# Six places for the routed pair results, asked for early, and two tiles' additions put before the split of the last expert's results

## The chip, the cores and the metric

The kernel runs on the 8 cores of one Trainium2 chip, every core with the same program and its own rows of the input. The metric is the device time in microseconds of the slowest core. Cores 0 to 3 are one die, cores 4 to 7 the other.

## The reference

The computation is one "macaron" block on x of shape (2, 1024, 512): a routed feed-forward layer, attention, and the same feed-forward layer again, each on a layer-normalised copy of x and added back to it.

```python
x = x + 0.5 * ffn(layernorm(x))
x = x + attn(layernorm(x))
x = x + 0.5 * ffn(layernorm(x))

def ffn(h):                      # 8 experts, 2 per token, hidden size 352
    probs = softmax(h @ router_w.T)
    vals, idx = top_k(probs, 2)  # vals divided by their sum
    for e in experts:
        gate, up = split(h @ gate_up[e].T)
        acc += combine[:, e] * ((silu(gate) * up) @ down[e].T)

def attn(h):                     # 16 heads of 32, blocks of 128 keys
    q, k, v = split(h @ w_qkv.T)
    return blockwise_softmax(q @ k.T / sqrt(32)) @ v @ w_out.T + b_out
```

## The kernel before, in words

A core computes 256 of the 2048 output rows (two tiles of 128). Since its attention needs the keys and values of its whole sequence, it runs the first feed-forward layer on all 1024 rows of that sequence (8 tiles of 128, `x_sb[:, t, :]`), then attention for its 256 queries, then the second feed-forward layer on those 256 rows.

In the first layer the tokens of each expert are gathered, multiplied, and the results of experts 0 to 6 are scattered by GpSimd into `y_rows` in HBM, one row for each token's first and second choice. The results of the last expert (`OWN`, number 7) never go there: ScalarE and VectorE split them from PSUM into a high and a low part (`own_hi` L1042, `own_low` L1631), and TensorE spreads them over the 8 tiles with a matrix of zeros and ones (`is_row`, made by `mark_own` L1623; the matmuls are `own_rows` L2241, in the order 0, 1, 2, 3, 6, 7, 4, 5).

So each of the 8 tiles of x receives two additions on VectorE before it is normalised: `add_own(t)` (L1636, one instruction, from PSUM) and `combine(0, t)` (L1589 and L1591, two instructions, from a "pair": the tile's first-choice and second-choice rows, loaded back from `y_rows`, 512 KB). There are two places for pairs, `pair[:, t % 2]`; their later use is as the attention's probabilities, and ahead of that the short results of the experts pass through one of them. `load_pairs(0)` on the SyncE queue asks for tiles 0 to 5 (L666), for tile t from 2 on when tile t - 2 has been added (`pairs_added`). Between tiles 3 and 4 it asks for the weights of V (L638), and tiles 6 and 7 are asked for behind the 12 copies of the first queries (L763).

The order of VectorE between the first layer and attention is a list written by hand, `DVE_PARTS`: "own" is `add_own`, "pair" is `combine`, "var" and "rstd" are the statistics of two tiles, "hT2" the low part of a transposed tile, "Q", "K split", "V split" and "K" the low parts of queries, weights and keys. `combine` of tiles 0 and 1 stands ahead of the list, behind the three `own_low` (in `wide_finish`). Every engine works through its own list in order; what waits holds up all that stands behind it. ScalarE's list is `ACT_BETWEEN` and `ACT_PARTS`, TensorE's is `key_order` with the `own_rows` between.

Behind the queries and the last two pairs, the SyncE queue copies the rows that mark the key blocks over all heads of `kst` (L766), then the first half of the keys of four heads in 12 copies (`stack_keys(0, 0)`, L600). The first matmuls for the attention maxima (L2186) wait for all 12.

The high parts go through ScalarE (`gu_hi`, `hT_hi`, `outT_hi`, `kT_hi`), the low parts through VectorE; TensorE multiplies high by high, low by high and high by low (L1839).

Of the kernel before, what the change touches and what calls it, by code (L numbers as in the profile page):

```python
# [36 lines left out]
P = 128  # L37
# [4 lines left out]
CHOSEN = 2  # L42
# [71 lines left out]
def macaron_block(nc, x, w_gu, w_dn, w_router, w_attn, b_out, consts, key_blocks, h_rows, y_rows, out):  # L114
# [93 lines left out]
    def value_units(*ts):  # L208
# [15 lines left out]
        [("own", 0), ("own", 1), ("var", 0), ("rstd", 0), ("pair", 2), ("pair", 3)] + tiles(0, 1),  # L224
        [("own", 2), ("own", 3), ("var", 1), ("Q", 0), ("rstd", 1), ("K split",), ("own", 4), ("own", 5)] + tiles(2, 3),
        [("pair", 4), ("V split",), ("K", 0, 0), ("pair", 5), ("var", 2), ("Q", 1), ("rstd", 2), ("pair", 6), ("pair", 7)] + tiles(4, 5),
# [27 lines left out]
    with ExitStack() as ctx:  # L254
# [109 lines left out]
        with ExitStack() as att:  # L364
# [6 lines left out]
            qst = sb(att, "qst", [P, HEADS, QUERIES], F32R)  # L371
            kst = sb(att, "kst", [P, 2, HG, TOK], F32R)
# [32 lines left out]
        pair_in, pairs_added = [sem(f"pair_in{n}") for n in range(2)], sem("pairs_added")  # L405
# [225 lines left out]
        def _(sp):  # L631
# [19 lines left out]
            def load_pairs(m):  # L651
# [109 lines left out]
            for t in range(TT - PER, TT):  # L761
                sp.wait_ge(pairs_added, t - 1)
                sp.dma_start(pair[:, t % 2, :, :], y_rows.rearrange("(c t p) d -> t p c d", c=CHOSEN, p=P)[t]).then_inc(pair_in[t % 2], 16)  # L763
            wait_gu_split(sp, K_ITEM)
            sp.wait_ge(key_rows_ready, 1)
# [165 lines left out]
        def _(act):  # L931
# [298 lines left out]
        def _(dve):  # L1230
# [334 lines left out]
            def wide_finish(i, before):  # L1565
# [12 lines left out]
                if e == OWN:  # L1578
                    mark_own(2)
                    for b in blocks.plain[0][i - 2:i + 1]:  # L1580
                        own_low(b)
                    for t in range(PER):
                        combine(0, t)

            def combine(m, t):

                n = (0, TT)[m] + t
                dve.wait_ge(pair_in[t % 2], 16 * (n // 2 + 1))
                link(v.scalar_tensor_tensor(out=x_sb[:, t, :], in0=pair[:, t % 2, 0, :], scalar=pair_weight[:, t, 0:1],  # L1589
# [783 lines left out]
```

## Time and profile before

| what | value |
|---|---|
| time, median of 3 runs | 463.8 us (461.53, 463.8 and 495.76) |
| profiled execution, its own time | 462.03 us |
| its span on the slowest core (core 5), first to last instruction | 460.2 us |
| TensorE busy, share of the span | 89% |
| VectorE busy | 68% |
| ScalarE busy | 46% |
| GpSimd busy | 24% |
| DMA packets of the SyncE and ScalarE queues, share of 16 engines | 43.4% |

The profiled execution's own time lies 1.8 us above its span; the two belong together, and sums on the rows of the trace are made on 462.03 us. The stretch of the change runs from about 175 us (the first pairs are asked for) to about 228 us (the first matmul for the maxima). PE is TensorE, DVE VectorE, ACT ScalarE, POOL GpSimd, SP SyncE; "SPq" is SyncE's queue while it issues a DMA. In a timeline row stand start, duration, engine, line, operation, output and input, the number of instructions and, in brackets, how long the engine was idle before and what ended that.

### The profile page before, as it was taken

What the parts mean: (1) busy time and instruction counts of PE and PEld (TensorE: products, weight loads), DVE (VectorE), ACT (ScalarE), POOL (GpSimd) and SP (SyncE); (2) the same over time, 40 slices, a digit from 0 to 9 for tenths busy, and PEclk for the clock granted to TensorE, in tenths of its full rate; (3) what the DMA queues carried; (4) which work ended last, traced back from release to release, by engine and by line L of the source; (5) the groups of instructions that cost most, each with busy time, mean ns of one, the idle gap of its engine ahead of it and who ended that gap; (6) DMA issues with size and microseconds to landing.
All of it is one profiled execution on the core that took longest, in us unless ns stands there. A gap on an engine that the chain in (4) does not pass through costs nothing.

```text
span 460.2 us, 7991 instructions; the slowest of 8 cores (449.5 to 460.2 us)
## 1 busy us (share of the span) xinstructions
PE 410.9 (89%) x2931; PEld 320.7 (70%) x2931; DVE 312.6 (68%) x726; ACT 213.8 (46%) x350; POOL 110.8 (24%) x124
## 2 busy tenths in 40 slices
PE   3887999999999889999898799998988977799995
PEld 3576988988998778587676566665554666677862
DVE  3976557755753737999745377698998764567545
ACT  1734355655553636324421735437566143365730
POOL 0005043344336220000001024152345302033100
PEclk9897999999999989999999899999989999799999
DMA  7983345765765542536613722133860787489222
GB/s 211 339 219 100 131 140 208 255 188 174 240 216 175 206 147 95 180 117 155 115 47 99 173 62 62 44 70 80 255 194 1 204 264 204 49 259 281 88 65 96
DMA packets 23157, 71.43 MB, mean 155 GB/s; under 512 B 4879, under 2 KB 7439, under 8 KB 20546
## 3 DMA queue, kind: packets, MB, share of 16 engines
q1 hardware_dynamic: 18898, 59.11, 43.4%
q0 software_dynamic: 4208, 11.67, 9.3%
q8 instruction: 28, 0.46, 0.4%
q14 instruction: 23, 0.19, 0.2%
HBM read 53.91 MB, written 9.44 MB: 138 GB/s over the span
## 4 chain that ended last, share of the span: by engine, by line
PE 60%; DVE 16%; DMA 9%; issue 5%; SPq 5%; ACT 3%; POOL 1%; DVEq 0%; POOLq 0%; ACTq 0%
PE ps L1839 27%; PE ps L2004 8%; DMA rows<-h_rows,token_row 5%; PE ps L2214 4%; SPq L600 4%; PE ps L2057 3%; PE ps L2186 3%; PE ps L1935 3%; DVE block_max L1688 3%; DMA x_sb<-x 2%; PE ps L2226 2%; DVE gu_lo L1248 2%; DMA pair<-y_rows 1%; PE ps L2291 1%; PE ps L2194 1%
## 5 line engine op out<-in xcount | busy, mean ns | idle before, releaser
L1248 DVE TENSOR_TENSOR gu_lo<-gu_raw,gu_hi 128x704 fp32r<-128x704 f32 (+1 forms) x67 | 55.2, 854 | 27.8 <-ACT gu_hi L940 19.6
L813 POOL DMA_INDIRECT rows<-h_rows,token_row x31 | 35.7, 1152 | 102.0 <-DVE result_row L1388 93.6
L1688 DVE TENSOR_REDUCE block_max<-ps 128x4 f32<-128x512 f32 x64 | 42.2, 686 | 19.4 <-PE ps L2186 18.8
L940 ACT ACTIVATE gu_hi<-gu_raw 128x704 fp32r<-128x704 f32 (+1 forms) x68 | 49.7, 756 | 11.7 <-PE ps L2291 9.3
L1210 ACT ACTIVATE pair<-ps 128x1024 f32<-128x1024 f32 x32 | 32.6, 1022 | 22.9 <-PE ps L2226 22.8
L921 POOL TENSOR_TENSOR x_sb<-x_sb,block_weight 128x256 f32<-128x256 f32 x27 | 20.3, 750 | 76.6 <-DVE block_weight L1731 76.1
L1839 PE MATMUL ps<-rowsT_hi,gu_hi 128*128 128x288 f32 (+1 forms) x192 | 35.5, 308 | 2.2 <-issue 2.2
L823 POOL DMA_INDIRECT y_rows<-y_sb,result_row x20 | 21.2, 1059 | 65.7 <-ACT y_sb L1034 62.3
L1034 ACT ACTIVATE y_sb<-ps 128x512 f32<-128x512 f32 (+1 forms) x29 | 15.0, 521 | 44.7 <-PE ps L2057 22.9
L2004 PE MATMUL ps<-dn_hi,actsT 128*128 128x512 f32 (+3 forms) x102 | 35.8, 408 | 0.0
L1856 PE MATMUL ps<-const 128*128 128x128 f32 x194 | 28.4, 307 | 7.2 <-DVE counts L1648 7.2
L1839 PE MATMUL ps<-rowsT_lo,gu_hi 128*128 128x288 f32 (+1 forms) x192 | 34.5, 302 | 0.4 <-issue 0.4
L2186 PE MATMUL ps<-kst,qst 96*128 96x512 f32 x64 | 28.1, 464 | 6.9 <-DVE block_max L1688 3.6
L1839 PE MATMUL ps<-rowsT_hi,gu_lo 128*128 128x288 f32 (+1 forms) x192 | 33.8, 298 | 0.1
L1856 PEld LDWEIGHTS ps<-const 128*128 128x128 f32 x194 | 26.8, 219 | 7.5 <-DVE counts L1648 7.2
L1449 DVE TENSOR_TENSOR rowsT_lo<-ps,rowsT_hi 128x512 fp32r<-128x512 f32 (+1 forms) x32 | 18.8, 587 | 18.6 <-ACT rowsT_hi L994 18.3
L1839 PEld LDWEIGHTS ps<-rowsT_hi,gu_hi 128*128 128x128 f32 (+1 forms) x192 | 28.4, 185 | 3.5 <-issue 2.6
L1839 PEld LDWEIGHTS ps<-rowsT_lo,gu_hi 128*128 128x128 f32 (+1 forms) x192 | 28.6, 186 | 0.6 <-issue 0.6
L1839 PEld LDWEIGHTS ps<-rowsT_hi,gu_lo 128*128 128x128 f32 (+1 forms) x192 | 28.4, 184 | 0.2 <-issue 0.2
L2186 PEld LDWEIGHTS ps<-kst,qst 96*128 96x128 f32 x64 | 11.8, 188 | 20.7 <-DVE block_max L1688 13.9
L1935 PE MATMUL ps<-const,rows 128*128 128x128 f32 (+1 forms) x124 | 18.6, 274 | 8.5 <-DMA rows<-h_rows,token_row 7.7
L1467 DVE TENSOR_TENSOR acts<-silu,ps 128x288 f32<-128x288 f32 (+1 forms) x24 | 10.9, 453 | 21.4 <-PE ps L1839 12.9
(208 smaller groups left out, 879.0 us busy)
## 6 DMA issues: line engine op xcount, KB each, us to landing
gu_raw<-w_gu SPq DMA_DIRECT2D x14, 1408.0 KB
dn_raw<-w_dn SPq DMA_DIRECT2D x12, 768.0 KB
pair<-y_rows SPq DMA_DIRECT2D x10, 512.0 KB, 5.2
kst<-kT_hi SPq DMA_DIRECT2D x62, 64.0 KB, 2.0
gu_raw<-w_attn SPq DMA_DIRECT2D x3, 1024.0 KB
dn_more<-w_dn SPq DMA_DIRECT2D x4, 768.0 KB, 11.2
x_sb<-w_gu SPq DMA_DIRECT2D x2, 1408.0 KB, 9.1
x_sb<-x SPq DMA_DIRECT2D x4, 512.0 KB, 7.8
```

What stands on the lines that cost most here:

```text
L813: nc.gpsimd.indirect_dma_start(out=rows[0:rows_of_block, slot, :], out_offset=None, in_=h_rows, in_offset=bass.IndirectOffsetOnAxis(ap=tok ...
L823: nc.gpsimd.indirect_dma_start(out=y_rows, out_offset=bass.IndirectOffsetOnAxis(ap=result_row[:, e, k:k + 1], axis=0), in_=y_sb[:, slot, : ...
L921: nc.gpsimd.tensor_tensor(weight_total[:, g % 2, :], weight_total[:, g % 2, :], block_weight[:, step % 2, :], ALU.add).then_inc(totals_add ...
L940: nc.scalar.activation(gu_hi[:, j % 2, cols], gu_raw[place][:, cols], ACT.Copy).then_inc(gu_hi_done, 1)
L1210: nc.scalar.activation(probsT[:, step % 2, :, :].rearrange("p h q -> p (h q)"), ps[:, banks, :].rearrange("p b q -> p (b q)"), ACT.Exp, sc ...
L1248: v.tensor_tensor(gu_lo[:, j % 2, cols], gu_raw[raw_place(j)[0]][:, cols], gu_hi[:, j % 2, cols].bitcast(F32), ALU.subtract).then_inc(gu_l ...
L1688: v.tensor_reduce(block_max[:, q, half * HALF_BLOCKS:(half + 1) * HALF_BLOCKS, h], bank.rearrange("p (j k) -> p j k", k=P), AX.X, ALU.max) ...
L1839: mm = pe.matmul(to, lhs(c, a), rhs(c, b), start=n == 0, stop=n == len(parts) - 1)
L1856: pe.matmul(ps[:, bank, 0:P], ident, ident, start=True, stop=True)
L1935: mm = pe.transpose(rows_bank(b)[:, c * many:(c + 1) * many], rows[0:many, slot, c * P:(c + 1) * P], ident[0:many, 0:many])
L2004: mm = pe.matmul(ps[0:SHORT if k == 2 else P, Y_BANKS[k], :], wide_acts(actsT_lo if a else actsT_hi, c)[:, PLACE[k]], (dn_lo if b else dn_ ...
L2186: mm = pe.matmul(bank, qst[0:STACK, g * HG + h, q * P:(q + 1) * P], kst[0:STACK, g % 2, h, half * BANK:(half + 1) * BANK], start=True, sto ...
```

## The change

The pairs get six places in place of two: 0 and 1 as before, 2 and 3 in the second raw weight buffer `gu_raw[1]` (free once the last expert's weights are split), 4 and 5 in `pair_late`, which lies where heads 2 and 3 of the first key buffer `kst` will be. Tiles 0 to 3 take places 0 to 3 and are asked for at once; tiles 4 and 5 take places 0 and 1 when tiles 0 and 1 have been added; then come the weights of V; tiles 6 and 7 take places 4 and 5 when tiles 2 and 3 have been added and the last expert's results are full. Since `pair_late` lies in `kst`, SyncE waits for all 8 additions ahead of the copy of the key-block rows.

On VectorE, `combine` of tiles 0 and 1 moves ahead of the three `own_low`, tiles 2 and 3 take the place behind them, tiles 4 and 5 go from the middle of the list to the place of 2 and 3, and tiles 6 and 7 stay. ScalarE gets one wait more, ahead of the high part of the first transposed tile: the first four tiles must have been added.

```diff
     DVE_PARTS = [
-        [("own", 0), ("own", 1), ("var", 0), ("rstd", 0), ("pair", 2), ("pair", 3)] + tiles(0, 1),
+        [("own", 0), ("own", 1), ("var", 0), ("rstd", 0), ("pair", 4), ("pair", 5)] + tiles(0, 1),
         [("own", 2), ("own", 3), ("var", 1), ("Q", 0), ("rstd", 1), ("K split",), ("own", 4), ("own", 5)] + tiles(2, 3),
-        [("pair", 4), ("V split",), ("K", 0, 0), ("pair", 5), ("var", 2), ("Q", 1), ("rstd", 2), ("pair", 6), ("pair", 7)] + tiles(4, 5),
+        [("V split",), ("K", 0, 0), ("var", 2), ("Q", 1), ("rstd", 2), ("pair", 6), ("pair", 7)] + tiles(4, 5),
...
+        def pair_place(m, t):
+            return t if m == 0 and t < 4 else t - 2 if m == 0 and t >= 6 else t % 2
+        def pair_tile(m, t):
+            place = pair_place(m, t)
+            if place < 2:
+                return pair[:, place, :, :]
+            if place < 4:
+                return gu_raw[1][:, (place - 2) * CHOSEN * D:(place - 1) * CHOSEN * D].rearrange("p (c d) -> p c d", c=CHOSEN)
+            return pair_late[:, place - 4, :, :]
...
-                for t in range(TILES[m] - (PER if m == 0 else 0)):
-                    n = (0, TT)[m] + t
-                    if n >= 2:
-                        sp.wait_ge(pairs_added, n - 1)
-                    sp.dma_start(pair[:, t % 2, :, :], tiles[t]).then_inc(pair_in[t % 2], 16)
-                    if m == 0 and t == 3:
-                        load_gu(V_ITEM)
+                for t in range(TILES[m]):
+                    if m == 0 and t == 2:
+                        wait_gu_split(sp, OWN)
+                    elif m == 0 and t in (4, 5):
+                        sp.wait_ge(pairs_added, t - 3)
+                    elif m == 0 and t >= 6:
+                        if t == 6:
+                            load_gu(V_ITEM)
+                            sp.wait_ge(y_full, blocks.n[0, OWN, LAST[0]])
+                        sp.wait_ge(pairs_added, t - 3)
+                    elif m:
+                        sp.wait_ge(pairs_added, TT)
+                    sp.dma_start(pair_tile(m, t), tiles[t]).then_inc(pair_in[pair_sem(m, t)], 16)
...
             stack_queries(0)
-            for t in range(TT - PER, TT):
-                sp.wait_ge(pairs_added, t - 1)
-                sp.dma_start(pair[:, t % 2, :, :], y_rows...[t]).then_inc(pair_in[t % 2], 16)
             wait_gu_split(sp, K_ITEM)
+            sp.wait_ge(pairs_added, TT)
             sp.wait_ge(key_rows_ready, 1)
             sp.dma_start(rows_of[:, 1:, :], ...)
...
                 if u[0] == "hT2":
+                    if u[1] == 0:
+                        act.wait_ge(pairs_added, 2 * PER)
...
                     mark_own(2)
+                    for t in range(PER):
+                        combine(0, t)
                     for b in blocks.plain[0][i - 2:i + 1]:
                         own_low(b)
-                    for t in range(PER):
+                    for t in range(PER, 2 * PER):
                         combine(0, t)
```

The next two pieces are VectorE's order at the end of the last expert, first before, then with the change. `is_row<-` is `mark_own`, `gu_lo<-ps` is `own_low`, the two lines with `pair_weight` are one `combine`, and the line with `own_weight` is `add_own`.

```order
L1623 TENSOR_TENSOR is_row<-shifted,const 128x1024 [waits up_full,rows_full]
L1631 TENSOR_TENSOR gu_lo<-ps,gu_hi 32x2x256 [waits y_copied]
L1631 TENSOR_TENSOR gu_lo<-ps,gu_hi 128x512 [waits y_copied] x2
L1589 SCALAR_TENSOR_TENSOR x_sb<-pair,pair_weight,x_sb 128x512 [waits pair_in0]
L1591 SCALAR_TENSOR_TENSOR x_sb<-pair,pair_weight,x_sb 128x512 [waits dve_step]
L1589 SCALAR_TENSOR_TENSOR x_sb<-pair,pair_weight,x_sb 128x512 [waits pair_in1,pairs_added]
L1591 SCALAR_TENSOR_TENSOR x_sb<-pair,pair_weight,x_sb 128x512 [waits dve_step]
L1636 SCALAR_TENSOR_TENSOR x_sb<-ps,own_weight,x_sb 128x512 [waits own_full,pairs_added]
```

With the change (the lines of the file have moved by 31):

```order
L1654 TENSOR_TENSOR is_row<-shifted,const 128x1024 [waits up_full,rows_full]
L1620 SCALAR_TENSOR_TENSOR x_sb<-pair,pair_weight,x_sb 128x512 [waits pair_in0]
L1622 SCALAR_TENSOR_TENSOR x_sb<-pair,pair_weight,x_sb 128x512 [waits dve_step]
L1620 SCALAR_TENSOR_TENSOR x_sb<-pair,pair_weight,x_sb 128x512 [waits pair_in1,pairs_added]
L1622 SCALAR_TENSOR_TENSOR x_sb<-pair,pair_weight,x_sb 128x512 [waits dve_step]
L1662 TENSOR_TENSOR gu_lo<-ps,gu_hi 32x2x256 [waits y_copied,pairs_added]
L1662 TENSOR_TENSOR gu_lo<-ps,gu_hi 128x512 [waits y_copied] x2
L1620 SCALAR_TENSOR_TENSOR x_sb<-gu_raw,pair_weight,x_sb 128x512 [waits pair_in2]
L1622 SCALAR_TENSOR_TENSOR x_sb<-gu_raw,pair_weight,x_sb 128x512 [waits dve_step]
L1620 SCALAR_TENSOR_TENSOR x_sb<-gu_raw,pair_weight,x_sb 128x512 [waits pair_in3,pairs_added]
L1622 SCALAR_TENSOR_TENSOR x_sb<-gu_raw,pair_weight,x_sb 128x512 [waits dve_step]
L1667 SCALAR_TENSOR_TENSOR x_sb<-ps,own_weight,x_sb 128x512 [waits own_full,pairs_added]
```

Two combines, four instructions, now stand between `mark_own` and `own_low`; between `own_low` and the first `add_own` there are four as before, of the next two tiles.

The second place is the SyncE queue from the pairs to the first copies of the keys, before and then with the change. `qst<-outT_hi` is the first of the 12 copies of queries (the other 11 are left out here), `kst<-kst` the copy of the key-block rows, `kst<-kT_hi` the first of the 12 copies of keys.

```order
L666 DMA pair<-y_rows 128x2x512 [waits short_out1,short_out0,filled,y_out1,y_out0]
L666 DMA pair<-y_rows 128x2x512
L666 DMA pair<-y_rows 128x2x512 [waits pairs_added] x2
L638 DMA gu_raw<-w_attn 128x2048 [waits gu_lo_done]
L666 DMA pair<-y_rows 128x2x512 [waits pairs_added] x2
L754 DMA qst<-outT_hi 32x2x256 [waits query_drained,own_full]
...
L763 DMA pair<-y_rows 128x2x512 [waits pairs_added] x2
L766 DMA kst<-kst 16x7x1024 [waits key_rows_ready,gu_lo_done]
L600 DMA kst<-kT_hi 32x512 [waits unit_drained]
```

With the change:

```order
L696 DMA pair<-y_rows 128x2x512 [waits short_out1,short_out0,filled,y_out1,y_out0]
L696 DMA pair<-y_rows 128x2x512
L696 DMA gu_raw<-y_rows 128x2x512 [waits gu_lo_done]
L696 DMA gu_raw<-y_rows 128x2x512
L696 DMA pair<-y_rows 128x2x512 [waits pairs_added] x2
L661 DMA gu_raw<-w_attn 128x2048 [waits gu_lo_done]
L696 DMA pair_late<-y_rows 128x2x512 [waits pairs_added,y_full]
L696 DMA pair_late<-y_rows 128x2x512 [waits pairs_added]
L782 DMA qst<-outT_hi 32x2x256 [waits query_drained,own_full]
...
L792 DMA kst<-kst 16x7x1024 [waits key_rows_ready,pairs_added,gu_lo_done]
L603 DMA kst<-kT_hi 32x512 [waits unit_drained]
```

All eight loads of pairs now stand ahead of the queries, and `kst<-kst` has a wait for `pairs_added` of its own.

The third place is VectorE's order from the low part of the V weights to the last pair, before and then with the change; `kT_lo` is the first half of the first keys, `outT_lo` the second unit of queries, the seven `ln`, `stats` and `moments` lines are the statistics of tiles 4 and 5 (of the five steps of "rstd" only the first stands here).

```order
L1248 TENSOR_TENSOR gu_lo<-gu_raw,gu_hi 128x512 [waits gu_hi_done] x3
L1672 TENSOR_TENSOR kT_lo<-ps,kT_hi 128x512 [waits unit_hi]
L1589 SCALAR_TENSOR_TENSOR x_sb<-pair,pair_weight,x_sb 128x512 [waits pair_in1,x_added]
L1591 SCALAR_TENSOR_TENSOR x_sb<-pair,pair_weight,x_sb 128x512 [waits dve_step]
L1274 BN_STATS stats<-x_sb 128x6 [waits x_added,pairs_added]
...
L1672 TENSOR_TENSOR outT_lo<-ps,outT_hi 128x512 [waits query_hi]
L1285 RECIPROCAL ln<-ln 128x2 [waits std_ready]
...
L1589 SCALAR_TENSOR_TENSOR x_sb<-pair,pair_weight,x_sb 128x512 [waits pair_in0]
```

With the change:

```order
L1276 TENSOR_TENSOR gu_lo<-gu_raw,gu_hi 128x512 [waits gu_hi_done] x4
L1703 TENSOR_TENSOR kT_lo<-ps,kT_hi 128x512 [waits unit_hi]
L1302 BN_STATS stats<-x_sb 128x6 [waits x_added]
...
L1703 TENSOR_TENSOR outT_lo<-ps,outT_hi 128x512 [waits query_hi]
L1313 RECIPROCAL ln<-ln 128x2 [waits std_ready]
...
L1620 SCALAR_TENSOR_TENSOR x_sb<-pair_late,pair_weight,x_sb 128x512 [waits pair_in2]
L1622 SCALAR_TENSOR_TENSOR x_sb<-pair_late,pair_weight,x_sb 128x512 [waits dve_step]
L1620 SCALAR_TENSOR_TENSOR x_sb<-pair_late,pair_weight,x_sb 128x512 [waits pair_in3,pairs_added]
```

The combine of tile 5 is gone from behind `kT_lo`, that of tile 4 from ahead of the V weights; those of tiles 6 and 7 stand where they stood.

## Rows read from the trace of the kernel before

**Rows 1.** The chain that ended last, core 5, 176 to 229 us: start, us, what.

```profile
187.78 6.08 DMA pair<-y_rows
...
214.99 4.11 SPq L600
...
226.01 2.01 DMA kst<-kT_hi
```

**Rows 2.** Timeline of TensorE, core 5: the first `own_rows`, the first maxima.

```profile
184.88 0.46 PE L2241 MATMUL ps<-gu_hi,is_row 32*128 32x512 f32 x1 [0.16 <-DVE gu_lo L1631]
...
228.16 0.93 PE L2186 MATMUL ps<-kst,qst 96*128 96x512 f32 x3 [1.82 <-DMA kst<-kT_hi]
```

**Rows 3.** Timeline of VectorE, core 5, 180 to 234 us.

```profile
180.18 1.21 DVE L1623 TENSOR_TENSOR is_row<-shifted,const 128x1024 fp32r<-128x1024 f32 x1
182.64 2.09 DVE L1631 TENSOR_TENSOR gu_lo<-ps,gu_hi 32x512 fp32r<-32x512 f32 x3 [1.25 <-ACT gu_hi L1042]
184.65 0.74 DVE L1589 SCALAR_TENSOR_TENSOR x_sb<-pair,pair_weight,x_sb 128x512 f32<-128x512 f32 x1
...
187.79 1.50 DVE L1636 SCALAR_TENSOR_TENSOR x_sb<-ps,own_weight,x_sb 128x512 f32<-128x512 f32 x2
...
193.95 0.75 DVE L1589 SCALAR_TENSOR_TENSOR x_sb<-pair,pair_weight,x_sb 128x512 f32<-128x512 f32 x1 [0.19 <-DMA pair<-y_rows]
...
211.10 0.68 DVE L1672 TENSOR_TENSOR kT_lo<-ps,kT_hi 128x512 fp32r<-128x512 f32 x1
...
213.27 1.29 DVE L1274 BATCH_NORM_STATS2 stats<-x_sb 128x6 f32<-128x512 f32 x2
...
216.40 0.75 DVE L1589 SCALAR_TENSOR_TENSOR x_sb<-pair,pair_weight,x_sb 128x512 f32<-128x512 f32 x1
...
220.01 0.75 DVE L1589 SCALAR_TENSOR_TENSOR x_sb<-pair,pair_weight,x_sb 128x512 f32<-128x512 f32 x1 [2.08 <-DMA pair<-y_rows]
...
228.67 2.48 DVE L1688 TENSOR_REDUCE block_max<-ps 128x4 f32<-128x512 f32 x4 [1.46 <-PE ps L2186]
232.99 2.48 DVE L1688 TENSOR_REDUCE block_max<-ps 128x4 f32<-128x512 f32 x4 [1.84 <-PE ps L2186]
```

**Rows 4.** Timeline of SyncE's queue, core 5: loads of pairs, key-block rows, later copies of keys.

```profile
175.05 13.09 SPq L666 DMA_DIRECT2D pair<-y_rows  x4
...
213.72 0.60 SPq L766 DMA_DIRECT2D kst<-kst  x1
...
242.08 0.56 SPq L600 DMA_DIRECT2D kst<-kT_hi  x1
...
255.63 0.57 SPq L600 DMA_DIRECT2D kst<-kT_hi  x1
```

**Rows 5.** DMA issues, core 5, 160 to 262 us: count, size, median us to landing.

```profile
pair<-y_rows SPq DMA_DIRECT2D x8, 512.0 KB, 5.0
...
kst<-kst SPq DMA_DIRECT2D x1, 448.0 KB, 10.1
```

**Rows 6.** Windows, core 5: us, busy of PE, PEld, DVE, ACT, POOL, PE clock, DMA, GB/s.

```profile
163.60:165.80 2.20, 0.00 (x0) 0.02 (x1) 0.00 (x0) 0.60 (x1) 1.23 (x2) 1.00 0.08 18
166.50:169.75 3.25, 3.25 (x15) 3.25 (x15) 0.69 (x1) 1.55 (x3) 0.01 (x1) 0.50 0.62 119
184.75:226.25 41.50, 40.44 (x196) 30.19 (x196) 36.62 (x76) 15.21 (x28) 1.04 (x1) 1.00 0.60 148
```

**Rows 7.** Timeline of ScalarE, core 5: the first values, then the statistics of tiles 4 and 5.

```profile
214.34 0.60 ACT L1184 ACTIVATE v_sb<-ps 128x512 f32<-128x512 f32 x1 [3.35 <-PE ps L1839]
215.07 0.20 ACT L957 ACTIVATE ln<-ln 128x2 f32<-128x2 f32 x1
```

**Rows 8.** Timeline of VectorE, core 0: the first maxima, as at the end of rows 3.

```profile
224.96 2.48 DVE L1688 TENSOR_REDUCE block_max<-ps 128x4 f32<-128x512 f32 x4
230.82 2.49 DVE L1688 TENSOR_REDUCE block_max<-ps 128x4 f32<-128x512 f32 x4 [3.38 <-PE ps L2186]
```

**Rows 9.** Window of core 0 between those two groups of maxima, columns as in rows 6.

```profile
225.75:229.00 3.25, 3.25 (x8) 2.60 (x9) 1.69 (x3) 0.84 (x2) 0.00 (x0) 0.50 0.41 105
```

More of the change, by code:

```diff
@@ L371, in macaron_block @@
             qst = sb(att, "qst", [P, HEADS, QUERIES], F32R)
+            with ExitStack() as late:
+                sb(late, "below_pairs", [P, 2 * TOK])
+                pair_late = sb(late, "pair_late", [P, 2, CHOSEN, D])
             kst = sb(att, "kst", [P, 2, HG, TOK], F32R)
@@ L404, in macaron_block @@
         sweeps = [Sweep(lambda name: sem(f"sweep{m}_{name}")) for m in range(len(TILES))]
-        pair_in, pairs_added = [sem(f"pair_in{n}") for n in range(2)], sem("pairs_added")
+        pair_in, pairs_added = [sem(f"pair_in{n}") for n in range(4)], sem("pairs_added")
         filled, own_marked, own_lo, own_full = sem("filled"), sem("own_marked"), sem("own_lo"), sem("own_full")
@@ L623, in table_of, with pair_sem, wait_pair_loaded @@
             return ps[:, 6 if e < FIRST_LISTS[m] and e % 2 else 7, 0:TILES[m]]
+        def pair_place(m, t):
[7 more added lines that the diff above has]
+            return pair_late[:, place - 4, :, :]
+        def pair_sem(m, t):
+            return pair_place(m, t) - (2 if pair_place(m, t) >= 4 else 0)
+        def wait_pair_loaded(engine, m, t):
+            earlier = [(i, n) for i in range(m + 1) for n in range(TILES[i]) if (i, n) < (m, t)]
+            engine.wait_ge(pair_in[pair_sem(m, t)], 16 * (1 + sum(pair_sem(*n) == pair_sem(m, t) for n in earlier)))
         def h_tile(m, t):
@@ L760, in _ @@
             stack_queries(0)
-            for t in range(TT - PER, TT):
-                sp.wait_ge(pairs_added, t - 1)
-                sp.dma_start(pair[:, t % 2, :, :], y_rows.rearrange("(c t p) d -> t p c d", c=CHOSEN, p=P)[t]).then_inc(pair_in[t % 2], 16)
             wait_gu_split(sp, K_ITEM)
+            sp.wait_ge(pairs_added, TT)
             sp.wait_ge(key_rows_ready, 1)
@@ L1587, in combine @@
                 n = (0, TT)[m] + t
-                dve.wait_ge(pair_in[t % 2], 16 * (n // 2 + 1))
-                link(v.scalar_tensor_tensor(out=x_sb[:, t, :], in0=pair[:, t % 2, 0, :], scalar=pair_weight[:, t, 0:1],
+                wait_pair_loaded(dve, m, t)
+                of = pair_tile(m, t)
+                link(v.scalar_tensor_tensor(out=x_sb[:, t, :], in0=of[:, 0, :], scalar=pair_weight[:, t, 0:1],
                                             in1=x_sb[:, t, :], op0=ALU.mult, op1=ALU.add))
-                v.scalar_tensor_tensor(out=x_sb[:, t, :], in0=pair[:, t % 2, 1, :], scalar=pair_weight[:, t, 1:2],
+                v.scalar_tensor_tensor(out=x_sb[:, t, :], in0=of[:, 1, :], scalar=pair_weight[:, t, 1:2],
                                        in1=x_sb[:, t, :], op0=ALU.mult, op1=ALU.add).then_inc(pairs_added, 1)
@@ L1766, in own_unit @@
                 elif u[0] == "pair":
-                    if u[1] in (PER * 2, PER * 2 + 1):
-                        dve.wait_ge(x_added, u[1] + 1)
                     combine(0, u[1])
```

## Prediction

> **What bounds the kernel now.** I read the view of the cores first (it names core 5 as the slowest, so all rows but two groups are core 5's), then the chain that ended last between the first layer and attention, then the timelines of the engines it passes through. The chain goes from the split of the last expert's results over additions of pairs to one load of a pair of 6.08 us, and later to SyncE's queue, where one copy of keys takes 4.11 us to issue, and the landing of the last copy of keys, issued at 226.01 and 2.01 us under way [rows 1]. The reader should see which engine is really held. TensorE is not held by the pairs: from 184.75 to 226.25 us it is busy for 40.44 of 41.50 us [rows 6]. It starts the spreading of the last expert's results 0.16 us after the last `own_low`, and stands next for 1.82 us ahead of the first maxima, for the keys [rows 2]. VectorE waits for pairs twice, 0.19 us for tile 3 and 2.08 us for tile 7 [rows 3]. So two things set this stretch on the slowest core: when `own_low` ends, since TensorE has hardly a gap from there to 226 us, and when the copies of keys land. The rest of the kernel follows from the first maxima, so I take a delay there to reach the end in full.
>
> **The change part by part.**
>
> *The two combines ahead of `own_low`.* `mark_own` ends at 180.18 + 1.21 = 181.39, and VectorE stands idle for 1.25 us until ScalarE's first high part is there at 182.64 [rows 3]. Two combines take 187.79 - 184.65 = 3.14 us [rows 3], so they fill the gap and run over: 181.39 + 3.14 = 184.53, which is 1.9 us behind 182.64. `own_low` follows in its 2.09 us and ends at 186.6. Behind the combines stand all three `own_low`, and for the last of these waits TensorE: the 1.9 us have no cover. TensorE's warm-up matmuls end just ahead of 184.88, so its gap grows from 0.16 to about 2.0 us. What the move saves on VectorE (tiles 0 and 1 no longer behind `own_low`) is taken by tiles 2 and 3, which now stand there: no gain.
>
> *The loads asked for early.* Tiles 4 to 7 come hidden: they are asked for at about 183 to 190 us and used from 194 on, with 5.0 us to landing [rows 5]. The waits of 0.19 and 2.08 us go. But the first is worth 0.19, and what is late next is TensorE and ScalarE, both 1.9 us later. Taking tile 4 from ahead of the V weights gains nothing where ScalarE has to make the high parts behind TensorE's queries. Tile 5 going from behind `kT_lo` saves VectorE one combine, about 1.6 us.
>
> *The weights of V* are asked for some 3.5 us earlier; they are used at 208 us, so that is worth nothing. ScalarE's new wait for four tiles is met long before (VectorE adds these ahead of the normalisation): nothing.
>
> *The gate of the key copies.* This is the costly part. Before, the key-block copy was issued at 213.72, right after the load for tile 7, which waited only for the addition of tile 5 [rows 4]. Now it waits for the addition of tile 7. Step by step: `kT_lo` ended at 211.10 + 0.68 = 211.78, now 213.7 with the 1.9 us. The statistics of tiles 4 and 5 need ScalarE's root, which stands in its list behind the first values. Those were copied from 214.34 to 214.94 and the root taken from 215.07 [rows 7]; both go 1.9 us later, to 216.2 and 217.0. The pair of tile 6 was added 216.40 - 215.07 = 1.3 us behind the root [rows 3, 7], so now from 218.3, and that of tile 7, without its wait, is done 3.1 us later, at 221.4. The key-block copy is thus issued 7.7 us later than before. Queued behind it are the 12 copies of keys, and behind those the second queries, which have time until the later groups.
>
> How long the 12 copies take then, the trace of before shows for one surrounding only, with a load of a pair asked for right ahead: 226.01 - 213.72 = 12.3 us to the last issue, with one issue of 4.11 us in it [rows 1, 4]. The nearest other row is the later run of 24 copies, 242.08 to 255.63, 23 steps of 0.59 us [rows 4]. By that the last of 12 is issued 0.6 + 11 x 0.59 = 7.1 us after the key-block copy and lands 2.0 us on, at 230.5; by the row of before it lands at 221.4 + 14.3 = 235.7. I take the first, since the long issue ended (214.99 + 4.11 = 219.1) close to when tile 7's load landed (220.0), and that load is gone from there. Landing moves from 228.0 to 230.5: 2.5 us later, with the other end at 7.7 us.
>
> The Perfetto Trace Analysis page of the Trainium skill (DMA Instruction, HWDGE) says that the shown span of a DMA's issue begins after its semaphore waits and holds the making of its descriptors, which can go on while the transfer runs when the buffer is full. By that rule the 4.11 us are a full buffer; with the pair's load as what fills it the sum is +2.5 us, with the slow key-block copy as what fills it +6 to 7.7 us.
>
> *TensorE's clock.* TensorE is done with the work ahead of the maxima at about 226.3 + 1.9 = 228.2 and would stand for some 2.4 us. In this trace a gap of 2.2 us was followed by 3.25 us at a granted clock of 0.50 (1.2 in place of 2.4 GHz) [rows 6], while the gap of 1.82 us was not. On core 0, where the clock was 0.50 in this very place [rows 9], the second group of maxima began 230.82 - 224.96 = 5.9 us behind the first [rows 8], on core 5 it was 232.99 - 228.67 = 4.3 us [rows 3]. So one fall costs 1.6 us, which is half of 3.25 us too. I count one fall, at the maxima; the gap of 2.0 us at the spreading lies between the two rows and can cost another 1.6 us.
>
> *Sum.* 2.5 us at the key copies (the 1.9 us of `own_low` are in it) and 1.6 us of clock: +4.1 us on the profiled execution's own 462.03 us, 466.1 us; on the median of the three runs, 463.8 us, it is 467.9. I say 467.0, between the two.
>
> **The rivals.**
>
> *The long issue stays.* The 4.11 us belong to the key-block copy itself: it took 10.1 us to land [rows 5], far over its 448 KB's share, and stands ahead of the keys in both kernels. Against it: nothing shows it without a pair's load in front. Then landing is 6.0 to 7.7 us later, and with one fall of the clock the time is 463.0 + 7.6 to 9.3, 470.6 to 472.3; with a second fall 473.9.
>
> *Not slower.* The copies of keys are what TensorE waits for (1.82 us), and the change empties SyncE's queue ahead of them. If VectorE adds tile 7 soon enough, they land no later than before, and TensorE's wait goes. The point from which this decides is a key-block copy issued at 228.0 - 9.1 = 218.9 us, 2.5 us ahead of what I worked out; it needs the combines ahead of `own_low` to cost nothing and the root not to wait for the values. For it speaks that 2.27 us of VectorE's waits surely go; against it that each of the two delays has its row. The time would be 462.0 - 1.8, some 460 to 462.5.
>
> The Trainium skill's page DMA: Bandwidth & Descriptors (Rules for kernel authors) tells to issue a DMA early and wait for it late, so that its fixed cost overlaps. By that rule the change gains VectorE's waits, 459.8 us; the trace agrees that loads asked for early leave no wait, and puts the price elsewhere, into the order of VectorE and the new wait of SyncE.
>
> *The first pairs are not there.* Tiles 0 to 3 are now asked for within about 1.5 us from 175.05, and the first is used 6.3 us later. The median landing is 5.0 us [rows 5], 6.08 us where a larger load follows at once [rows 1]. If sharing makes it the 10.1 us that the slowest row shows [rows 5], VectorE stands 3.7 us ahead of `own_low`, and TensorE with it: 467 + 1 to 3.7, 468 to 470.7.
>
> **How the numbers follow.** The forecast, one long gap at the key copies and one fall (465 to 469 with either base and the second fall): 0.50. The long issue stays: 0.25. Not slower: 0.15. The first pairs late: 0.10. A measurement of this kernel tells about 2% from no change, 9.3 us; that is below 454.5 or above 473.1. Nothing that I can price gets to 454.5: 0.02. Above 473.1 needs the long issue and both falls, or that with late pairs: 0.12. The rest is 0.86. The range goes from inside the case of not slower, 461.5, to the end of the long issue's case, 473.0.
>
> **What would show it.** Right: `own_low` begins some 1.9 us behind `mark_own`'s end plus the old gap; no VectorE wait for pairs; the key-block copy is issued behind the addition of tile 7, about 8 us later against `own_low`'s old end; TensorE's gap ahead of the maxima grows from 1.8 to 2.4 us or more, and the clock falls to 0.50 behind it. The issue of the second copy of keys tells the long-issue rival: 0.6 or about 4 us. Wrong: if TensorE's gap ahead of the spreading stays below 1 us, or the copies of keys land no later against the end of the last expert than before, the sum falls, and with it the sign.

## The result and the profile after

The changed kernel takes 475.6 us (median of 4 runs, 471.77 to 477.1) against 462.9 us beside it (461.53, 462.86 and 463.8): 1.028 times the time of before, with an interval of 1.021 to 1.035. A run of before of 495.76 us, 7% above the fastest, was in the chip's slower state and is left out, as such runs are from all ratios below. The change is slower, by some 12.9 us, where 4.1 us were forecast, and outside the range given.

The cores end between 458.0 and 470.0 us (before between 449.5 and 460.2 us), and the three that end last have the three lowest clocks. Three of the eight lines:

```profile
core 3: 458.0 us, clock 0.978
core 4: 464.8 us, clock 0.967
core 5: 470.0 us, clock 0.946
```

The chain that ended last, core 5 (start, us, what), answers to [rows 1]:

```profile
180.03 0.76 DVE x_sb L1622
180.81 1.89 DVE gu_lo L1662 x3
...
182.84 14.62 PE ps L2270 x30
...
225.00 0.76 DVE x_sb L1622
225.82 0.58 SPq L792
...
227.07 4.20 SPq L603
...
236.88 2.01 DMA kst<-kT_hi
...
239.03 2.35 PE ps L2215 x4
```

Two things are new in it. `own_low` (L1662) now stands right behind the second combine, so VectorE leads into the spreading. And the key-block copy (L792) leaves right behind the combine of tile 7, where before it left behind the load for tile 7, which waited only for the addition of tile 5 [rows 4]. On core 5 that is 225.82 - 182.70 = 43.1 us behind the end of `own_low`, against 213.72 - 184.73 = 29.0 before [rows 3, 4]. On core 3, whose clock had stayed up until then, `own_low` ended at 181.69 and it is 34.2 us:

```profile
215.84 0.58 SPq L792 DMA_DIRECT2D kst<-kst  x1
```

The long issue among the copies of keys, here 4.20 us, has stayed.

TensorE's timeline on core 5, for [rows 2], with two equal products of the spreading between:

```profile
182.84 0.47 PE L2270 MATMUL ps<-gu_hi,is_row 32*128 32x512 f32 x1 [1.75 <-DVE gu_lo L1662]
...
183.47 0.50 PE L2270 MATMUL ps<-gu_hi,is_row 128*128 128x512 f32 x1
...
185.92 0.80 PE L2270 MATMUL ps<-gu_hi,is_row 128*128 128x512 f32 x1
...
239.03 2.35 PE L2215 MATMUL ps<-kst,qst 96*128 96x512 f32 x4 [5.97 <-DMA kst<-kT_hi]
```

The gap ahead of the spreading went from 0.16 to 1.75 us, that ahead of the maxima from 1.82 to 5.97. The product of 0.50 us at 183.47 takes 0.80 at 185.92: the clock fell between. The windows (columns as in [rows 6]) of the two stretches at the lower clock on core 5, and of the spreading on core 3, where the clock did not fall:

```profile
184.25:204.75 20.50, 20.50 (x53) 12.99 (x52) 12.76 (x27) 3.12 (x6) 1.03 (x1) 0.50 0.38 116
235.50:245.75 10.25, 6.72 (x15) 4.94 (x16) 2.49 (x4) 0.00 (x0) 0.00 (x0) 0.50 0.41 102
```

```profile
181.83:204.00 22.17, 22.17 (x116) 15.91 (x116) 20.34 (x43) 6.20 (x11) 1.04 (x1) 1.00 0.38 135
```

In 20.5 us core 5 does 53 products, all of them at 0.50 (1.2 GHz); core 3 does 116 in 22.2 us. The same first 30 products of the spreading take 14.6 us on core 5 and 9.0 on core 3. In [rows 6] the whole stretch from 184.75 to 226.25 was at 1.00. Those stretches are what VectorE now waits for (timeline of core 5, answering to [rows 3]):

```profile
176.54 1.21 DVE L1654 TENSOR_TENSOR is_row<-shifted,const 128x1024 fp32r<-128x1024 f32 x1
177.68 0.74 DVE L1620 SCALAR_TENSOR_TENSOR x_sb<-pair,pair_weight,x_sb 128x512 f32<-128x512 f32 x1
...
199.10 1.42 DVE L1703 TENSOR_TENSOR hT_lo<-ps,hT_hi 128x512 fp32r<-128x512 f32 x2 [4.27 <-ACT hT_hi L1180]
...
207.49 0.69 DVE L1703 TENSOR_TENSOR outT_lo<-ps,outT_hi 128x512 fp32r<-128x512 f32 x1 [3.85 <-ACT outT_hi L1180]
...
239.83 2.49 DVE L1719 TENSOR_REDUCE block_max<-ps 128x4 f32<-128x512 f32 x4 [6.37 <-PE ps L2215]
246.50 2.48 DVE L1719 TENSOR_REDUCE block_max<-ps 128x4 f32<-128x512 f32 x4 [4.19 <-PE ps L2215]
```

On seven cores no wait for a pair is left on VectorE, as forecast; on core 5 there stand in their place 4.27 and 3.85 us for high parts that ScalarE gets late from the slow TensorE. On core 6 the pair of tile 1 landed 7.00 us after it was asked for, and VectorE waited for it ahead of `own_low`, which made this core's gap at the spreading 2.65 us:

```profile
178.32 0.75 DVE L1620 SCALAR_TENSOR_TENSOR x_sb<-pair,pair_weight,x_sb 128x512 f32<-128x512 f32 x1 [0.93 <-DMA pair<-y_rows]
```

On core 5 again, ScalarE's root for tiles 4 and 5 comes behind the first values, as in [rows 7]:

```profile
221.06 0.60 ACT L1212 ACTIVATE v_sb<-ps 128x512 f32<-128x512 f32 x1 [3.29 <-PE ps L1868]
221.55 0.20 ACT L983 ACTIVATE ln<-ln 128x2 f32<-128x2 f32 x1
```

The loads themselves (DMA issues: count, size, median us to landing; [rows 5]) got slower, 5.9 to 8.1 us in place of 5.0, and on core 5 still nobody waits for them:

```profile
pair<-y_rows SPq DMA_DIRECT2D x4, 512.0 KB, 5.9
gu_raw<-y_rows SPq DMA_DIRECT2D x2, 512.0 KB, 8.1
...
pair_late<-y_rows SPq DMA_DIRECT2D x2, 512.0 KB, 7.8
kst<-kst SPq DMA_DIRECT2D x1, 448.0 KB, 6.8
```

One distance sums the stretch up on each core: from the end of `own_low` to the first maxima. Before it was 42.9 to 44.6 us on the eight cores. After, it is 47.3 to 47.4 on cores 0, 2, 3 and 7, where the clock stayed up at the spreading, and 53.3 to 56.4 on cores 1, 4, 5 and 6, where it fell. At the first maxima the clock fell on all eight cores, for 6.8 to 10.2 us; before, it fell there on cores 0 and 3 alone, for 3.4 us.

### The profile page after: what moved, and what is told of

It reads as the page before. It is cut to its first block, busy times and chain, and to the rows that moved or that the text cites. A ratio compares the mean times of both kernels' runs of the same rounds, so it can differ in the third digit from the quotient of the medians.

```text
span 470.0 us, 7991 instructions; the slowest of 8 cores (458.0 to 470.0 us)
## 1 busy us (share of the span) xinstructions
PE 419.2 (89%) x2931; PEld 326.2 (69%) x2931; DVE 312.1 (66%) x726; ACT 213.8 (46%) x350; POOL 110.3 (23%) x124
## 4 chain that ended last, share of the span: by engine, by line
PE 69%; DVE 14%; issue 5%; DMA 4%; ACT 4%; SPq 3%; POOL 0%; DVEq 0%; POOLq 0%; ACTq 0%
PE ps L1868 30%; PE ps L2033 7%; PE ps L2270 5%; PE ps L2086 5%; PE ps L2243 4%; PE ps L2215 4%; SPq L603 3%; PE ps L1964 3%; DVE block_max L1719 2%; DMA rows<-h_rows,token_row 2%; PE ps L2255 2%; PE ps L2223 2%; PE ps L1885 2%; DMA x_sb<-x 1%; PE ps L2320 1%
## 5 line engine op out<-in xcount | busy, mean ns | idle before, releaser
L2215 PE MATMUL ps<-kst,qst 96*128 96x512 f32 x64 | 29.9, 496 | 9.8 <-DMA kst<-kT_hi 6.7
L849 POOL DMA_INDIRECT y_rows<-y_sb,result_row x20 | 20.5, 1023 | 61.6 <-ACT y_sb L1060 59.4
L1868 PE MATMUL ps<-rowsT_lo,gu_hi 128*128 128x288 f32 (+1 forms) x192 | 33.1, 294 | 0.0
L2215 PEld LDWEIGHTS ps<-kst,qst 96*128 96x128 f32 x64 | 12.8, 204 | 23.8 <-DVE block_max L1719 13.9
L1868 PEld LDWEIGHTS ps<-rowsT_lo,gu_hi 128*128 128x128 f32 (+1 forms) x192 | 27.5, 179 | 0.0
L1495 DVE TENSOR_TENSOR acts<-silu,ps 128x288 f32<-128x288 f32 (+1 forms) x24 | 10.9, 452 | 23.2 <-PE ps L1868 13.7
L2255 PE MATMUL ps<-qst,kst 112*128 112x256 f32 x128 | 21.8, 293 | 2.0 <-DVE qst L1728 2.0
## 6 DMA issues: line engine op xcount, KB each, us to landing
gu_raw<-w_gu SPq DMA_DIRECT2D x14, 1408.0 KB, 10.2
```

The lines of the kernel that those rows point to most:

```text
L1868: mm = pe.matmul(to, lhs(c, a), rhs(c, b), start=n == 0, stop=n == len(parts) - 1)
L2215: mm = pe.matmul(bank, qst[0:STACK, g * HG + h, q * P:(q + 1) * P], kst[0:STACK, g % 2, h, half * BANK:(half + 1) * BANK], start=True, sto ...
L2255: mm = pe.matmul(ps[:, SCORE_BANK + 2 * (step % 2) + h // 2, h % 2 * QUERIES:(h % 2 + 1) * QUERIES], kst[0:MAXIMA, g % 2, h, kt * P:(kt + ...
```

## The experiments

Theory A: the change has two prices, a cold TensorE behind the new gap at the spreading, and key copies gated by the last addition with the key-block copy clogging the queue ahead of them. Theory B: the gate alone. The table gathers what the traces of all kernels show. "Gap" is TensorE's idle time ahead of the spreading, "fell" on how many of the eight cores the clock went to 0.50 in the spreading, "kept" and "cold" the distance from `own_low` to the first maxima on cores where it didn't and did, "issue" the longest issue among the 12 copies of keys. Ratios are against the kernel before, run on the same chip.

| kernel | ratio | gap | fell | kept | cold | issue |
|---|---|---|---|---|---|---|
| before | 1 | 0.16-0.17 | 0 | 42.9-44.6 | - | 3.5-4.3 |
| the change | 1.028 (1.021-1.035) | 1.75-2.65 | 4 | 47.3-47.4 | 53.3-56.4 | 4.1-4.2 |
| e1, VectorE's order of before | 1.012 (1.005-1.018) | 0.16-0.17 | 0 | 48.6-49.5 | - | 4.0-4.6 |
| e2, more warm-up | 1.017 (1.008-1.025) | 0-1.24 | 0 | 47.3-47.6 | - | 4.2-4.3 |
| e3, key-block copy last | 1.021 (1.014-1.029) | 1.75-2.92 | 6 | 44.1-44.2 | 49.9-52.8 | 0.6-1.7 |
| e4, before, two combines moved | 1.017 (1.012-1.022) | 1.75-1.76 | 5 | 42.7-44.7 | 48.9-53.8 | 3.0-4.3 |
| e5, before, key-block copy last | 0.995 (0.991-0.998) | 0.16 | 0 | 41.3-42.3 | - | 0.6-1.8 |
| e6, before, no warm-up | 465.6 and 468.4 us, no ratio | 1.50 | 6 | 42.8-42.9 | 49.1-52.5 | 2.8-4.3 |
| e7, e2 and e3 together | 1.005 (1.000-1.009) | 0 | 0 | 43.1-44.3 | - | 0.6-1.6 |
| f1, free key copies | 0.998 (0.994-1.002) | 0.16-0.17 | 0 | 42.0 | - | 0.6 |
| f3, three places | 0.994 (0.991-0.996) | 0.16-0.17 | 0 | 41.3 | - | 0.6-1.7 |
| g2, before, half the warm-up | 462.2 us, no ratio | 0.83 | 1 | 42.7-44.7 | 49.0 | 2.8-4.4 |

**e1, the change with VectorE's order of before.** The six places and the gate stay.

```diff
-                    for t in range(PER):
-                        combine(0, t)
                     for b in blocks.plain[0][i - 2:i + 1]:
                         own_low(b)
-                    for t in range(PER, 2 * PER):
+                    for t in range(PER):
                         combine(0, t)
```

(and the list `DVE_PARTS` and VectorE's wait for `add_own` ahead of the pairs of tiles 4 and 5 as before.)

> The change with VectorE's order as before (own_low ahead of the combines of tiles 0 and 1); the six places and the new waits of SyncE and ScalarE stay. Theory A (two prices: the gap of 1.75 us ahead of the spreading, behind which TensorE's clock stays at 0.50 for 13 to 20 us on some cores and costs 6 to 9 us there, and the key copies gated by the addition of tile 7): the gap goes back to about 0.2 us, the clock stays 1.00 up to the maxima, the gap of some 6 to 8 us ahead of the maxima stays; 465 to 468 us, ratio 1.005 to 1.012. Theory B (the gate alone costs it all, the low clock at the spreading is covered by waits of VectorE and ScalarE): no better than the change, 473 to 477 us, ratio 1.025.

Measured: 1.2% above before. TensorE on core 0:

```profile
185.57 0.46 PE L2270 MATMUL ps<-gu_hi,is_row 32*128 32x512 f32 x1 [0.16 <-DVE gu_lo L1660]
198.20 0.71 PE L1868 MATMUL ps<-hT_hi,gu_hi 128*128 128x256 f32 x4 [0.56 <-DVE hT_lo L1701]
...
234.07 2.35 PE L2215 MATMUL ps<-kst,qst 96*128 96x512 f32 x4 [6.47 <-DMA kst<-kT_hi]
```

The gap at the spreading and the falls there go; the gap at the maxima does not, nor does the fall of the clock at it, which lasts 6.8 to 10.2 us on all eight cores. So the gate, with the long issue behind it, has a price of its own, and by these ratios over half of the loss is elsewhere. A new wait of 0.56 us for `hT_lo` shows; f3 takes it up.

**e2, the change with more warm-up matmuls.** They fill TensorE's gap, and nothing is moved.

```diff
-WARM_OWN, WARM_QUERIES = 6, 2
+WARM_OWN, WARM_QUERIES = 14, 2
```

> The change with 14 warm-up matmuls in place of 6 ahead of the spreading, so that TensorE does not stand while own_low is late; nothing comes earlier. Theory A: no core shows a granted clock of 0.50 between the spreading and the maxima; the 1.9 us of own_low and the gate stay; 465 to 468 us, ratio 1.005 to 1.012, as the cores 3 and 7 of the change that had no fall there. Theory B: 473 to 477 us.

Measured: 1.7% above before in place of 2.8%, more than the 0.5 to 1.2% expected; no core cold, 47.3 to 47.6 us on all eight. On cores 2 and 4 late first pairs left gaps of 1.24 and 1.18 us, and the clock did not fall behind them either. The difference to the change, 1.1% or 5 us, is the clock's price at the spreading by this pair; the two intervals overlap, so its size is loose.

**e3, the change with the key-block copy behind the 12 copies of keys.** All wait for all additions as before.

```diff
             sp.wait_ge(pairs_added, TT)
             sp.wait_ge(key_rows_ready, 1)
+            stack_keys(0, 0)
             sp.dma_start(rows_of[:, 1:, :], ...)
-
-            stack_keys(0, 0)
```

> The change with the copy of the key-block rows issued behind the 12 copies of keys in place of ahead of them; all waits stay. If the issue of 4.2 us belongs to that copy: no issue over 1.8 us among the 12, the gap ahead of the maxima falls from 6.0 to about 2 us, and the time by 4 to 6 us, to 469 to 472 us (ratio 1.015), the falls at the spreading staying. If it belongs to the loads of pairs or to the start of the 12: it stays with the gap of 6 us and 475 us.

Measured: 2.1% above before, where 1.5% was expected; the gap ahead of the maxima falls to 1.7 to 3.0 us. SyncE's queue on core 5, the end of the keys, the key-block copy and the next two copies of queries:

```profile
231.77 0.57 SPq L603 DMA_DIRECT2D kst<-kT_hi  x1
232.39 0.63 SPq L793 DMA_DIRECT2D kst<-kst  x1
233.12 4.84 SPq L782 DMA_DIRECT2D qst<-outT_hi  x2
```

The long issue has moved with the key-block copy: two issues take 4.84 us where two take 1.21 otherwise, so one takes 4.2. It is so on all eight cores, and again on all in e5 and e7. The long issue is thus the key-block copy's, met by the first or second issue behind it, and not the pairs'. Where the clock was kept, the first maxima are back at 44.1 and 44.2 us.

**e4, the kernel before with the two combines ahead of `own_low`, and nothing else.**

```diff
+                    for t in range(PER):
+                        combine(0, t)
                     for b in blocks.plain[0][i - 2:i + 1]:
                         own_low(b)
-                    for t in range(PER):
-                        combine(0, t)
```

> The kernel before with one edit: the combines of tiles 0 and 1 stand ahead of own_low; two places, loads and SyncE's order as before. Theory A: the gap ahead of the spreading is 1.75 us, some cores show 0.50 behind it for over 10 us; 468 to 472 us on the slowest core, ratio 1.01 to 1.02. Theory B: at most the 1.9 us of own_low, 463 to 465 us, ratio 1.000 to 1.004.

Measured: 1.7% above before. TensorE on core 0, then on core 3:

```profile
185.65 0.47 PE L2241 MATMUL ps<-gu_hi,is_row 32*128 32x512 f32 x1 [1.75 <-DVE gu_lo L1631]
...
234.37 0.93 PE L2186 MATMUL ps<-kst,qst 96*128 96x512 f32 x3 [1.49 <-DMA kst<-kT_hi]
```

```profile
185.63 0.47 PE L2241 MATMUL ps<-gu_hi,is_row 32*128 32x512 f32 x1 [1.75 <-DVE gu_lo L1631]
...
228.21 0.94 PE L2186 MATMUL ps<-kst,qst 96*128 96x512 f32 x3 [1.25 <-DMA kst<-kT_hi]
```

The same gap at the same time, and 6.2 us between the first maxima: core 0 was at 0.50 from 187.6 to 201.25, core 3 not at all in this stretch. The move by itself costs 7.8 us (1.7%), with the gate of before. Theory B falls.

**e5, the kernel before with the key-block copy last**, the edit of e3 without the change.

> The kernel before, with the key-block copy issued behind the 12 copies of the first keys in place of ahead of them. Theory A (the long issue belongs to the key-block copy): no issue among the 12 copies of keys takes over 1 us, although the loads of tiles 6 and 7 still stand right ahead of them; TensorE's gap ahead of the first maxima (0.6 to 1.8 us before) is gone or is now a wait for the key-block rows; the first maxima begin 0.5 to 1.8 us earlier against the end of own_low (42.4 to 43 us in place of 42.9 to 44.6), and the time is 0 to 2 us below before. Rival (the long issue belongs to whatever bulk stands ahead of the keys, so a pair's load does it too): one issue of about 4 us stays among the 12, and the time is that of before.

Measured: 0.5% below before (0.2 to 0.9%). SyncE's queue on core 0:

```profile
215.72 0.59 SPq L600 DMA_DIRECT2D kst<-kT_lo  x1
...
222.06 1.77 SPq L600 DMA_DIRECT2D kst<-kT_hi  x1
223.87 0.63 SPq L767 DMA_DIRECT2D kst<-kst  x1
224.60 4.81 SPq L754 DMA_DIRECT2D qst<-outT_hi  x2
```

The 4 us are gone from the keys although two loads of pairs stand right ahead of them, so theory A's account of the issue holds. One part missed: issues of 1.5 to 1.8 us remain on four cores, which no run explains. TensorE no longer waits for the keys, and the clock falls at the first maxima on no core; core by core they come 1.1 to 3.3 us earlier than before, more than the 0.5 to 1.8 expected. The long issue is not all of that: with the copy out of their way the loads for tiles 6 and 7 land sooner. VectorE's wait for tile 7 is 0 to 2.2 us, before 2.1 to 4.4, and waits of TensorE of 0.7 to 1.1 us for `hT_lo` behind it, on six cores before, are gone.

**e6, the kernel before without warm-up matmuls ahead of the spreading.** This opens a gap with nothing moved.

```diff
-WARM_OWN, WARM_QUERIES = 6, 2
+WARM_OWN, WARM_QUERIES = 0, 2
```

> The kernel before without the six warm-up matmuls ahead of the spreading of the last expert: nothing else is moved, no pair and no copy. TensorE then stands for 1.3 to 1.8 us before the first own_rows. Theory A (the price is the granted clock behind a gap of that size): on some of the cores the clock falls to 0.50 behind the gap and stays there for 13 us or more, own_low to the first maxima goes from about 44 to 50 us or more there, and the time is 3 to 8 us above before. Rival (the clock fell in the changed kernels because of the two combines, that is, with the delay of own_low itself or the earlier VectorE traffic): no fall, and the time within 1 us of before, since the matmuls left out were not on the path.

Measured: 465.6 and 468.4 us, against a median of 460.7. The windows of the spreading on core 2, where the clock fell, and on core 3, where it did not, behind the same gap of 1.50 us:

```profile
181.00:202.50 21.50, 21.36 (x52) 13.18 (x53) 14.25 (x29) 3.50 (x7) 1.04 (x1) 0.52 0.45 147
```

```profile
184.00:202.50 18.50, 18.50 (x86) 12.39 (x87) 16.69 (x38) 5.20 (x10) 1.04 (x1) 1.00 0.52 171
```

On core 2 the maxima came 52.4 us behind `own_low`, on core 3 42.9. A gap opened with nothing moved does it; neither the combines nor `own_low`'s delay are needed.

**e7, e2 and e3 together**: both prices off, the gate and both orders kept.

> The change with both prices taken off but its orders and its gate kept: 14 warm-up matmuls in place of 6, and the key-block copy issued behind the 12 copies of keys (all of them still behind the addition of tile 7). Theory A (the two prices are all of it): no fall of the clock at the spreading on any core, no issue over 1 us among the copies of keys, 44 to 45 us from own_low to the first maxima on all cores, and 462 to 465 us: within 1% of before, own_low's 1.9 us being what stays. Rival (something further is lost, in the additions moved or in the weights of V asked for early): 467 us or more, with TensorE's gaps elsewhere between own_low and the maxima.

Measured: 0.5% above before (0 to 0.9%), 2 us. No fall at the spreading, and no long issue, though one of 1.2 to 1.6 us stays on four cores. That the 2 us are `own_low`'s 1.9 us fits, but was not tried by itself, and something else is of that size: at the first maxima the clock fell for 3.4 us on all eight cores, before on two, and the second group of maxima begins 5.4 to 5.9 us behind the first in place of 4.3.

**f1, free key copies.** The order of VectorE as in e1; `pair_late` lies in the second key buffer, so the first keys wait for no addition.

```diff
-                sb(late, "below_pairs", [P, 2 * TOK])
+                sb(late, "below_pairs", [P, HG * TOK])
...
+            stack_keys(0, 0)
+            stack_queries(1)
             sp.wait_ge(pairs_added, TT)
             sp.wait_ge(key_rows_ready, 1)
             sp.dma_start(rows_of[:, 1:, :], ...)
-
-            stack_keys(0, 0)
-            stack_queries(1)
```

> Six places asked for early, VectorE's order of before, places 4 and 5 in the second key buffer in place of the first, so that the copies of the first keys wait for no addition; the key-block copy and the wait for all additions behind the copies of keys and of the second queries. Theory A: no gap at the spreading, no long issue among the copies of keys, no VectorE wait for a pair; the first maxima 41 to 43.5 us behind own_low on all cores, or a wait for the key-block rows in their place; 459 to 462 us, 0 to 1% faster than before. Rival (the early loads themselves cost, by colliding with the last expert's or TensorE's traffic): 464 us or more although both prices are off.

Measured: the same as before, 0.2% below with an interval that holds 0. The next issue stands 11.7 to 12.8 us behind the key-block copy here, when that copy has landed (6.8 us), and it takes 0.56 us: in these runs the copy makes an issue long only if that issue comes while it is under way. The distance is 42.0 us on all cores, 0.7 more than in e5. TensorE on core 2 shows where:

```profile
194.55 0.71 PE L1868 MATMUL ps<-hT_hi,gu_hi 128*128 128x256 f32 x4 [0.59 <-DVE hT_lo L1701]
```

**f3, three further places, none in the raw weight buffer**, so that ScalarE's wait for four additions goes.

```diff
-            return t if m == 0 and t < 4 else t - 2 if m == 0 and t >= 6 else t % 2
+            return (0, 1, 2, 3, 0, 1, 4, 2)[t] if m == 0 else t
...
-                    if u[1] == 0:
-                        act.wait_ge(pairs_added, 2 * PER)
```

(the rest as f1; tiles 2 and 3 are asked for when the last expert's results are full, tiles 6 and 7 when four are added.)

> The kernel with free copies of keys once more (VectorE's order of before, key-block copy behind the copies of keys), but with three further places, all in the second key buffer, and none in the second raw weight buffer; so ScalarE's wait for the first four additions, ahead of the first transposed high part, is gone. In the kernel with six places and VectorE's order of before, TensorE stood 0.59 us for hT_lo and the first maxima began 42.0 us behind own_low; with the key-block copy moved and no other edit it was 41.3 on all but one core. Theory: the new wait of ScalarE is that 0.7 us, so here it is 41.3 us, with TensorE nowhere waiting for hT_lo, and 0.3 to 0.8% faster than before, the same as the key-block copy moved alone: the early loads earn nothing, since the tile-7 wait they remove has TensorE ahead of it. Rival (the early loads do earn something, hidden in the last run by ScalarE's wait): 40.5 us or less, over 0.8% faster. Other rival (the 0.7 us come from the weights of V or from colliding transfers): 42.0 stays.

Measured: 41.3 us on all eight cores, TensorE nowhere waiting for `hT_lo`, 457.8 us, 0.6% below before (0.4 to 0.9%). So the 0.7 us go with ScalarE's new wait, under VectorE's order of before, or with the places that call for it. And f3, with every load early and no wait for a pair, equals e5, which has the two places and the late loads of before: the early loads earn nothing that these runs can measure. In the traces they earn 1.0 us on one core, core 5 of e5, where the first maxima come after 42.3 us because TensorE stands 0.88 us for `hT_lo` behind a late pair.

**g2, the kernel before with half the warm-up.**

```diff
-WARM_OWN, WARM_QUERIES = 6, 2
+WARM_OWN, WARM_QUERIES = 3, 2
```

> The kernel before with three warm-up matmuls in place of six. TensorE then stands some 0.7 to 0.9 us ahead of the first own_rows. If a gap of that size already brings the clock down there, some cores show 0.50 for 13 us or more behind it and some 50 us from own_low to the first maxima, as without any warm-up matmul; if not, all cores keep 1.00 and 43 to 45 us. One look; theory A leans to the second on most cores, since in the trace of before a gap of 1.82 us at the maxima was without a fall on core 5.

Measured: a gap of 0.83 us and a fall on core 1 alone. The more warm-up, the fewer falls, in one trace each: 6 of 8 cores at 1.50 us, 1 of 8 at 0.83, none at 0.16.

## Why the prediction was wrong

*Right.* The two combines fill VectorE's 1.25 us and run over; `own_low` stands right behind them, and TensorE's gap at the spreading came out at 1.75 us where 2.0 were forecast. The waits for the later pairs went and earned nothing that the times show. The key-block copy hangs on tile 7's addition: 34.2 us behind `own_low`'s end on core 3, 29.0 before; with the 1.9 us of `own_low` that is 7.1 us later, forecast 7.7. The clock fell at the maxima, on all eight cores. The rival of late first pairs came on core 6 alone, with 0.93 us.

*Read from one core.* That TensorE is not held by the pairs holds for core 5. On six other cores before, VectorE waited 4.0 to 4.4 us for tile 7's pair, and TensorE stood 0.7 to 1.1 us for `hT_lo` behind it. On five of the six the keys came later still, so that taking this wait away could bring nothing there.

*The step that chose 2.5 us for the copies of keys failed.* It took the long issue to be the pair's load's, on one coincidence of times. It is the key-block copy's own: 4.1 to 4.2 us on all cores after, 0.6 to 1.7 in e3 once that copy stands behind. By that the key copies land not 2.5 but nearly 6 us later: 47.3 us to the maxima plus the 1.9 us, against 43.4 on core 5 before, is 5.8. That is the rival's 6.0, which had 0.25. The Trainium skill, Perfetto Trace Analysis (DMA Instruction, HWDGE), says that the shown span of a DMA's issue holds the making of its descriptors, and that the transfer may start before that ends if they do not all fit the buffer. By that reading a sum of 6 to 7.7 us stood beside the forecast for exactly this case. The trace agrees in so far as the long issue goes with the 448 KB copy, which takes 6.8 us to land. But the copy's own issue takes 0.58 us, and as a rule it is the second one behind it that takes 4.2; that a buffer was full, no run shows.

*The price of a fall of the clock was mis-sized.* "One fall costs 1.6 us" came from 3.25 us at 0.50 at the maxima [rows 8, 9]. Half of the stretch is right, its length is not: at the spreading the low clock lasted 13.7 to 20.5 us and cost 6 to 9 (core 5 against core 3: 56.3 - 47.3 = 9.0). At the maxima it lasted 10.25 us on core 5, and the second group of maxima began 6.67 us behind the first, against 4.32 on core 5 before [rows 3]: 2.35 us more.

*And only one fall was counted.* The forecast counted the fall at the maxima, which came, and let the one at the spreading be a mishap of 1.6 us, since 2.0 us lay between a gap without and one with a fall. There the clock fell on 4 of 8 cores, and that fall is the dearer one. The metric is the slowest core, so a price that half of the cores pay is paid in full.

*The sum again, from the runs.* The warm-up gives back 1.1% (e2), the copy put last another 1.2% (e7 against e2; with it the fall at the maxima shrinks from 6.8 to 10.2 us to 3.4), and 0.5% stay: 5.3 + 5.5 + 2.1 = 12.9 us. The split depends on the order; with the copy last first, it is 3.1 and 7.7. The intervals of these ratios reach 0.4 to 0.8% to either side, so each of the first two terms holds within some 4 to 5 us only. That both prices exist rests on the traces, in which the falls and the long issue go with the edit that should take them off.

*Left open.* Whether the 2 us that stay in e7 are `own_low`'s delay or the fall at the maxima is open. Why the second raw weight buffer's and `pair_late`'s loads landed in 8 us was not followed, as nobody waited.

## What to carry to other kernels

An idle time of TensorE is priced by where it falls: count the stretch behind it that could run at half the clock, not the length of the gap, and take the slowest of the cores. Warm-up matmuls sized for one order of VectorE have to be sized again when that order changes. Before a DMA is gated later, find which transfer makes the issues behind it long; putting that one transfer last gained more here (0.5%) than asking for every load early (nothing that could be measured).

## What the runs showed of the hardware

The clock fell in the spreading on 22 cores in five of the traces. On each of them it rose only 0.9 to 7.4 us behind the end of the first 30 products of the spreading, once products of other operands had run. In those stretches TensorE was busy throughout, by the profile (20.50 of 20.50 us on core 5 of the change). The Trainium skill, TensorE: Matmul & The Clock Gate (Part 1), says that "the default state is throttled, and activity releases the throttle". By that rule a busy engine would have been released; here it was busy and not released for 13.7 to 20.5 us, and the measurement decides. What keeps the clock down there is open. Ahead of the same products, gaps of 0.16 us brought no fall on any of 40 cores, those of 0.83 us one on 8, of 1.50 us six on 8, of 1.75 us and more fifteen on 24; with 14 warm-up matmuls ahead of the gap, those of 1.18 and 1.24 us brought none on 2.
